# A patch embedding done inside the rounds of a two-layer selective scan, instead of in a stage ahead of them

## What was changed

The embedding stage and its product in DRAM are gone. The scan stage loads each group's pixels itself, twice over: 96 partitions hold the 3 x 16 pixel rows of a patch at the left and, shifted by eight pixels, at the right half of the patch. ScalarE copies a group's columns into eight blocks of 429 (VectorE for the first two groups); TensorE multiplies them with W in eight products that share the accumulator of the sums, four in each of two rounds; ScalarE takes each half out and GpSimd adds the halves. The embedded group is kept in one of four buffers until the decoder adds it, so it is not loaded again. The sums over the states, which had stood in slots 4 and 6 and in 0 and 2 of the next round, stand in slots 6, 6 and 7 and, for the last two pairs, in slot 1 of the next round, with eight buffers for the weighted states where there were four. The second layer's input has two buffers that take turns, and ScalarE's copy of it for the decoder is gone (its bias is put into the decoder's). W is ordered and turned in the setup.

```diff
--- before.py
+++ after.py
-def embed_patches(nc, x, W, b_tok, pos, identity_ready, ident, proj_dram, stored):
...
-LAG_H, LAG_Y = 1, 4
+LAG_H = 1
+ROWS = CH * PSZ
+HALF_E = PSZ // 2
+PATCHES = G * NPATCH
...
-        h0 = sb("h0", [D, G, L])
-        h0_again = sb("h0_again", [D, G, L])
+        xg = [sb(f"xg{i}", [2 * ROWS, G, PW, PH * PSZ]) for i in range(2)]
+        xc = sb("xc", [2 * ROWS + 2, HALF_E, PATCHES])
+        w_rows = sb("w_rows", [D, CH * PSZ * PSZ])
+        w_order = sb("w_order", [D, HALF_E, 2 * ROWS])
+        w_tok = sb("w_tok", [2 * ROWS + 2, HALF_E, D])
+        h0_half = [sb(f"h0_half{i}", [D, PATCHES]) for i in range(2)]
+        h0 = [sb(f"h0_{i}", [D, G, L]) for i in range(4)]
         h0c = sb("h0c", [D, T])
         sq = sb("sq", [D, T])
         lnv0, lnv = sb("lnv0", [D, T]), sb("lnv", [D, T])
         rstd0 = sb("rstd0", [D, T])
-        hin = [sb(f"hin{i}", [D, T]) for i in range(2)]
-        resid = [sb(f"resid{i}", [D, T]) for i in range(2)]
+        hin0 = sb("hin0", [D, T])
+        hin1 = [sb(f"hin1_{i}", [D, T]) for i in range(2)]
+        hin_of = lambda l, g: hin1[g % 2][:, :] if l else hin0[:, :]
+        resid = sb("resid", [D, T])
...
-        hc = [sb(f"hc{i}", [P, 2, T]) for i in range(RING)]
+        hc = [sb(f"hc{i}", [P, 2, T]) for i in range(PAIRS)]
...
+        def load_images(sp, g):
+            i = g % 2
+            for half in range(2):
+                e0 = HALF_E * half
+                for c in range(CH):
+                    r0 = ROWS * half + PSZ * c
+                    for k in range(G):
+                        sp.dma_start(xg[i][r0:r0 + PSZ, k, :, 0:PH * PSZ - e0],
+                                     x[first_of(g) + k, c, :, e0:].rearrange("(w q) j -> q w j", q=PSZ)).then_inc(x_in[i], 16)
...
+        def copy_first(dve, g):
+            dve.wait_ge(x_in[g % 2], every_image)
+            at_least(dve, embedded, g)
+            for e in range(HALF_E):
+                nc.vector.tensor_copy(xc[0:2 * ROWS, e, :], columns_of(xg[g % 2], e)).then_inc(copied_first, 1)
+        def copy_columns(act, g, es):
+            act.wait_ge(x_in[g % 2], every_image * (g // 2 + 1))
+            for e in es:
+                act.wait_ge(embedded, 2 if g == 2 else part_of(g - 1, e // (HALF_E // 2)) + 1)
+                nc.scalar.activation(xc[0:2 * ROWS, e, :], columns_of(xg[g % 2], e), ACT.Copy).then_inc(copied, 1)
+        def embed(pe, g, half, es):
+            first, last = (0, HALF_E) if half is None else (HALF_E // 2 * half, HALF_E // 2 * (half + 1))
+            for e in es:
+                k = 2 * ROWS + 2 if e == 0 else 2 * ROWS
+                if g < 2:
+                    pe.wait_ge(copied_first, HALF_E * g + e + 1)
+                else:
+                    pe.wait_ge(copied, HALF_E * (g - 2) + e + 1)
+                ins = pe.matmul(y_ps[:, 0:PATCHES], w_tok[0:k, e, :], xc[0:k, e, :],
+                                start=(e == first), stop=(e == last - 1))
+            if es[-1] == last - 1:
+                ins.then_inc(embedded, 1)
+        def part_of(g, half):
+            return g if half is None else 2 * g - 2 + half
+        def take_embedded(act, g, half):
+            m = part_of(g, half)
+            act.wait_ge(embedded, m + 1)
+            if half is None:
+                nc.scalar.activation(patches_of(h0[g]), y_ps[:, 0:PATCHES].rearrange("d (g p) -> d g p", g=G),
+                                     ACT.Copy).then_inc(emb_read, 1)
+            else:
+                at_least(act, h0_made, g - 2)
+                nc.scalar.activation(h0_half[half][:, :], y_ps[:, 0:PATCHES], ACT.Copy).then_inc(emb_read, 1)
+        def add_halves(pool, g):
+            pool.wait_ge(emb_read, parts_done(g))
+            at_least(pool, dec_mm, g - 3)
+            halves = [t[:, :].rearrange("d (g p) -> d g p", g=G) for t in h0_half]
+            nc.gpsimd.tensor_tensor(patches_of(h0[g % 4]), halves[0], halves[1], ALU.add).then_inc(h0_made, 1)
+        def begin_y(pe, l, s, g, parts):
 
             at_least(pe, gelu_made, s)
-            pe.matmul(y_ps[:, 0:T], skip[:, l, :], hin[l][:, :], start=True, stop=False,
+            pe.wait_ge(emb_read, parts)
+            pe.matmul(y_ps[:, 0:T], skip[:, l, :], hin_of(l, g), start=True, stop=False,
                       skip_group_check=True).then_inc(y_begun, 1)
 
...
-                    ins = pe.matmul(y_ps[32 * r:32 * (r + 1), 0:T], gather[:, q, :], hc[i % RING][:, k, :], start=False,
+                    ins = pe.matmul(y_ps[32 * r:32 * (r + 1), 0:T], gather[:, q, :], hc[i][:, k, :], start=False,
...
-            at_least(pool, summed, c - RING + 1)
-            nc.gpsimd.tensor_tensor(hc[r][:, :, :], h[r][:, :, :],
+            at_least(pool, summed, c - PAIRS + 1)
+            nc.gpsimd.tensor_tensor(hc[j][:, :, :], h[r][:, :, :],
...
-        def keep_hin(act, l, g):
-            wait_hin(act, l, g)
-            at_least(act, dec_mm if l else hin_next, g)
-            nc.scalar.activation(resid[l][:, :], hin[l][:, :], ACT.Identity, bias=ln_b[:, l:l + 1]).then_inc(resid_made, 1)
+        def keep_hin(act, g):
+            wait_hin(act, 0, g)
+            at_least(act, hin_next, g)
...
-            pe.wait_ge(resid_made, s + 1)
-            pe.wait_ge(again_in, 16 * G * (g + 1))
+            pe.wait_ge(hin_next, g + 1)
             pe.wait_ge(mm_free, taken)
             pe.matmul(mm, w_dec[:, :], yn[:, :], start=True, stop=False)
-            pe.matmul(mm, w_dec[:, :], resid[1][:, :], start=False, stop=False)
-            pe.matmul(mm, ident[:, :], flat(h0_again), start=False, stop=True).then_inc(dec_mm, 1)
+            pe.matmul(mm, w_dec[:, :], hin_of(1, g), start=False, stop=False)
...
+        def embedded_in(r):
+            g = r // 2 + (2 if r % 2 else 1)
+            return (g, 1 - r % 2) if r and g < ngroup else None
+        COPIES = (((6, (0,)), (7, (1, 2))), ((1, (3,)), (4, (4,)), (6, (5, 6)), (7, (7,))))
+        def copied_in(r, j):
+            g = r // 2 + 2
+            return [(g, es) for slot, es in COPIES[r % 2] if slot == j and g < ngroup]
...
+            def images(g):
+                if g < 4:
+                    sp.wait_ge(copied_first, HALF_E * (g - 1))
+                else:
+                    sp.wait_ge(copied, HALF_E * (g - 3))
+                load_images(sp, g)
...
+                if r == 0:
+                    pe.wait_ge(w_made, 2)
+                    pe.wait_ge(ones_in, 16 * (1 + G))
+                    embed(pe, 0, None, range(HALF_E))
                 for j in range(PAIRS):
                     if pairs is not None:
                         spread_dx(pe, pairs[0], pairs[1], j)
@@ -749,13 +673,13 @@
                             spread_dt(pe, pairs[0], pairs[1], j + 1)
                     if j == PAIRS - 1 and pre is not None:
                         spread_dt(pe, pre[0], pre[1], 0)
-                    if pairs is not None and j % 2 == 0:
-                        if j >= LAG_Y:
-                            if j == LAG_Y:
-                                begin_y(pe, pairs[0], pairs[1])
-                            sum_two(pe, pairs[1], j - LAG_Y)
-                        elif post is not None:
-                            sum_two(pe, post[1], PAIRS - LAG_Y + j)
+                    if pairs is not None and j == 6:
+                        begin_y(pe, *pairs, parts_before_y(emb))
+                        sum_two(pe, pairs[1], 0)
+                    if pairs is not None and j == 7:
+                        sum_two(pe, pairs[1], 4)
+                    if post is not None and j == 1:
+                        sum_two(pe, post[1], 6)
...
                     if here("dec", j, post):
                         post1_pe_dec(pe, post[1], post[2], at["dec"])
+                    if pairs is not None and j == 6:
+                        sum_two(pe, pairs[1], 2)
+                    if r == 0 and j == 3:
+                        pe.wait_ge(emb_read, 1)
+                        embed(pe, 1, None, range(HALF_E))
+                    if emb is not None and j in (3, 4):
+                        if j == 3 and post is not None:
+                            pe.wait_ge(gelu_made, post[1] + 1)
+                        if r == 1 and j == 3:
+                            pe.wait_ge(emb_read, 2)
+                        first, n = HALF_E // 2 * emb[1], HALF_E // 4
+                        embed(pe, *emb, range(first + n * (j - 3), first + n * (j - 2)))
...
+                if r == 0:
+                    take_embedded(act, 0, None)
                 for j in range(PAIRS):
                     if pairs is not None and j + 1 < PAIRS:
                         decay(act, pairs[0], pairs[1], j + 1)
                     if j == PAIRS - 1 and pre is not None:
                         decay(act, pre[0], pre[1], 0)
-                    if here("resid", j, pairs):
-                        keep_hin(act, pairs[0], pairs[2])
+                    if r == 0 and j == 5:
```

(118 more changed lines are left out.)

78 lines of the change are left out of this document (45 added, 33 removed).

## The computation

```python
# x [128, 3, 176, 208]; patches of 16 x 16 x 3 pixels, 11 x 13 = 143 of them; D = 128; 2 layers; 16 states
patches = x.reshape(B, C, PW, P1, PH, P2).transpose(0, 2, 4, 3, 5, 1).reshape(B, PW * PH, P1 * P2 * C)
h = concatenate([cls, einsum('bnp,dp->bnd', patches, W) + b], axis=1) + pos_emb
h = concatenate([cls_tok, h], axis=1)                  # 128 images x 145 tokens x 128
# the selective scan; its input is layernorm(h), its output is added to h
for i in range(2):
    A = -exp(A_log[i]); Bm = h_in @ W_B[i] + b_B[i]; Cm = h_in @ W_C[i] + b_C[i]
    dt = softplus(h_in @ W_dt[i] + b_dt[i])
    a = exp(dt[..., None] * A); u = (dt * h_in)[..., None] * Bm[:, :, None, :]
    _, s = associative_scan(_combine, (a, u), axis=1)          # s[t] = a[t] * s[t-1] + u[t]
    y = gelu(einsum('bln,bldn->bld', Cm, s) + D_skip[i] * h_in) @ W_mix[i] + b_mix[i]
    h_in = h_in + (layernorm(y) * ln_g[i] + ln_b[i])
h = h + h_in @ W_dec + b_dec
h = h + ffn(layernorm(h))                              # attention, then one of eight experts for each token
```

## The kernel as it stood

| | |
|---|---|
| time, median of 3 runs | 4031.4 us (4030.71 to 4040.84) |
| profiled execution: its time, its span | 4027.07 us, 4025.4 us |
| granted TensorE clock, mean | 0.948 |
| TensorE matmul busy | 3591.3 us (89%) |
| VectorE busy | 2922.8 us (73%) |
| ScalarE busy | 2536.8 us (63%) |
| GpSimd busy | 2173.0 us (54%) |
| moved by DMA | 175.39 MB |

### One profiled run, no edit

How to read it: one execution, slowest core, us unless ns; L and a number is a source line. 1 busy time by engine, 2 the same in 40 slices (tenths; PEclk the granted TensorE clock), 3 DMA queues, 4 the chain that set the end, 5 groups by cost and what they waited for, 6 DMA issues and landing times. The chain is left out here.

```text
span 4025.4 us, 82509 instructions
## 1 busy us (share of the span) xinstructions
PE 3591.3 (89%) x29335; PEld 1826.9 (45%) x29335; DVE 2922.8 (73%) x4131; ACT 2536.8 (63%) x4741; POOL 2173.0 (54%) x1574
## 2 busy tenths in 40 slices
PE   6995899999999999999999994799999999995998
PEld 4662233333332333333333331466666666664998
DVE  4543899999999999999999993244544444434665
ACT  2432778887787888887878872355555555542554
POOL 0002678888877888888788872023333333323444
PEclk9996999999999999999999995799999999977999
DMA  6531111111111111111111102111111111112332
GB/s 272 235 144 21 10 14 14 14 14 14 14 19 15 15 14 14 14 14 14 14 15 18 15 10 58 34 32 37 44 43 38 38 38 37 33 29 64 94 93 74
DMA packets 480129, 175.39 MB, mean 44 GB/s; under 512 B 403118, under 2 KB 464849, under 8 KB 475504
## 3 DMA queue, kind: packets, MB, share of 16 engines
q1 hardware_dynamic: 458976, 127.30, 15.0%
q0 software_dynamic: 14128, 38.06, 2.6%
q10 hardware_dynamic: 6624, 4.75, 0.4%
HBM read 120.32 MB, written 52.16 MB: 43 GB/s over the span
## 5 line engine op out<-in xcount | busy, mean ns | idle before, releaser
L504 POOL TENSOR_TENSOR hc<-h_ring,c_st 128x870 f32<-128x870 f32 x688 | 1286.3, 1877 | 395.6 <-DVE h_ring L496 323.3
L496 DVE TENSOR_TENSOR_SCAN h_ring<-a,dx_ps 128x870 f32<-128x870 f32 x688 | 1352.8, 1966 | 23.5
L481 ACT ACTIVATE a<-dt_ps,a_neg 128x432 f32<-128x432 f32 x1376 | 778.8, 618 | 159.4 <-PE dt_ps L440 150.2
L440 PE MATMUL dt_ps<-dt,spread 32*128 32x435 f32 x2752 | 831.8, 583 | 0.6 <-POOL dt L564 0.4
L440 PE MATMUL dx_ps<-dtx,spread 32*128 32x435 f32 x2752 | 694.0, 581 | 116.7 <-DVE h_ring L496 116.1
L489 DVE TENSOR_TENSOR dx_ps<-dx_ps,b_st 128x870 f32<-128x870 f32 x688 | 720.6, 1047 | 90.3 <-PE dx_ps L440 88.9
L1272 DVE TENSOR_REDUCE mx<-s_ps 128x4 f32<-128x580 f32 x320 | 243.8, 763 | 514.6 <-PE s_ps L1241 513.4
L440 PEld LDWEIGHTS dx_ps<-dtx,spread 32*128 32x128 f32 x2752 | 208.3, 185 | 587.5 <-DVE h_ring L496 383.1
L1347 POOL TENSOR_TENSOR oT<-o_sb,rec 128x290 f32<-128x290 f32 x128 | 99.8, 802 | 469.0 <-ACT rec L1339 469.0
L471 PE MATMUL y_ps<-hc,gather 128*32 128x435 f32 x2752 | 330.7, 553 | 16.3 <-POOL hc L504 16.3
L440 PEld LDWEIGHTS dt_ps<-dt,spread 32*128 32x128 f32 x2752 | 290.9, 185 | 101.5 <-ACT a L481 97.3
(11 more groups left out here) (289 smaller groups left out, 5925.1 us busy)
## 6 DMA issues: line engine op xcount, KB each, us to landing
slab<-in_x_dram SPq DMA_DIRECT2D x11, 4992.0 KB, 18.1
rows_c<-rows SPq DMA_DIRECT2D x152, 129.0 KB
h<-outb SPq DMA_DIRECT2D x43, 217.5 KB, 2.2
hT<-h SPq DMA_DIRECT2D x32, 290.0 KB, 3.1
h<-proj SPq DMA_DIRECT2D x129, 71.5 KB, 3.9
h_again<-proj SPq DMA_DIRECT2D x129, 71.5 KB, 3.9
proj<-res POOLq DMA_DIRECT2D x11, 832.0 KB, 12.2
hW<-h SPq DMA_DIRECT2D x32, 256.0 KB, 3.4
```

Of the source, the lines that this page charges most:

```text
L440: return pe.matmul(out, spread[32 * r:32 * (r + 1), q, :, :].rearrange("d e n -> d (e n)"), src[32 * r:32 * (r + 1), :], start=True, stop= ...
L481: nc.scalar.activation(a[r][:, k, :, 1:L], dt_ps[:, k, 0:T].rearrange("d (g l) -> d g l", g=G)[:, :, 1:L], ACT.Exp, scale=a_neg[:, l, 4 * ...
L496: nc.vector.tensor_tensor_scan(h[r][:, :, :].rearrange("p k t -> p (k t)"), a[r][:, :, :, :].rearrange("p k g l -> p (k g l)"), u, 0.0, AL ...
L504: nc.gpsimd.tensor_tensor(hc[r][:, :, :], h[r][:, :, :], c_st[l][:, :].rearrange("p (o t) -> p o t", o=1).broadcast_to([P, 2, T]), ALU.mul ...
```

## Expected

VectorE was taken to bound the rounds at 23.8 us each. From 4031 us, 285 were taken off for the head and 43 added for waits, giving 3789; the prediction was 3785 us, range 3735 to 3870.

## Measured

New time over old: 1.0117, so slower.

The kernel takes 4077.9 us (median of four runs, 4065.9 to 4089.8) where the one before takes 4032.9: a ratio of 1.0117, with a 95% interval of 1.0091 to 1.0144. It is slower by 1.2%, and 208 us above the upper end of the range that was given.

The account below looks back on a forecast made before the run.

Parts of the forecast that it names:

- The head: Before the first round: embedding stage removed, about 30 us of loads, copies and products added; first product at about 60 us, saving 285.
- the term for VectorE's waits in the rounds: In the 86 rounds: VectorE waits somewhat for its spread products or decays, 0.5 us a round, 43 us in all.
- crowded with sums: Last slots of a round: sums crowd them, given as a reason for VectorE's waits of 0.5 us a round.
- The size of a copy: ScalarE, each round: four column copies and one accumulator read at 0.53 us, bringing its 19.0 us to 21.4 of 23.8.
- The strongest way to the other side: In the rounds: TensorE becomes the bound, ScalarE's queue behind it, 27.2 us or more a round, 4040 us; slower had 0.03.
- The added products: TensorE, each round: four products with W, two in succession beginning 0.73 us apart, about 3 us.

## Review

### Why the prediction was wrong

The forecast was 3785 us, in a range of 3735 to 3870, with a chance of 0.96 for faster. It came out as 4078 us against 4033, 1.2% slower.

- The head was right. Removing the embedding stage was to take away 285 us; the first product of the rounds was expected at about 60 us and moved from 345.7 to 50.6 us, which is 295 us, and the first scan from 364.7 to 88.5 us, which is 276 us.
- The step that failed is the term for VectorE's waits in the rounds. Each engine's added work was set against VectorE's 23.8 us a round, TensorE and ScalarE were found to fit, and waits of 0.5 us a round, 43 us in all, were added. The rounds became longer by 3.6 us each, 308.5 us in all (from 2107.1 to 2415.6 us). Busy time that fits into a round says nothing of when in the round it stands, on engines that work in a fixed order.
- The main cause is the order of the work on TensorE and ScalarE: VectorE waits for pairs that TensorE spreads too late, in two places of a round, whose eight pairs are numbered 0 to 7. Added up over the whole trace, what stands between the starts of two scans beyond the 2.96 us of one pair grew from 74 to 382 us. Ahead of pairs 4 and 5, behind the wait for the gelu and the products with W, it grew by 220 us (17 to 237); ahead of pairs 7 and 0, behind the sums over the states, by 86 (55 to 141).
- In the first place most of it is ScalarE's column copies. With them cut to 8 of 429 columns, 164.0 of the 308.5 us were back, 163 of them there, and the kernel took 0.9707 of the time of the kernel before. The 57 us that remained there stand, by the trace, behind the products with W at full clock.
- In the second place it is the sums, which the forecast named only as "crowded with sums". Moved into the last slots of a round in the kernel before, with its embedding stage and no embedding in the rounds, they alone lengthened the rounds by 138.8 us and the kernel by 3.2% (4169.5 against 4039.3 us). But only 95 us of that stand ahead of pairs 7 and 0; nearly all the rest, 40 us, is ahead of pair 5, behind products at half clock, and in the kernel after with the copies cut the clock was at 1.00. So 164.0 and 138.8 come near 308.5 in part by luck, and they must not be added up.
- The size of a copy was wrong by three quarters. It was priced at 0.53 us, from a copy of 435 elements out of the accumulators, and took 0.94. With the same number of elements read in runs of neighbours it took 0.57, and the kernel 0.9823 of the time before where the change has 1.0117: the distance between elements alone costs 119 us. With that priced rightly the change would still have been forecast as faster, since the total of ScalarE's work, about 23.0 us a round, would still have fitted into 23.8.
- The place of the copies cost about as much as that, and the two overlap: together they are more than the 165 us that cutting the copies gave. Three of the eight stood ahead of the gelu in ScalarE's queue, TensorE sat idle ahead of the gelu's product, and behind it came two products with W before the next pair was spread, all at half clock; VectorE lost 4.31 us in the pair of rounds shown. With all eight at full size moved to slots 3 to 6 the kernel took 3985.5 us against 4034.4, a ratio of 0.9898: faster than before, with the same work. The gains of nearer elements and of the better place were not tried together.
- TensorE's clock was not in the forecast at all. It had been at 0.99 and fell to 0.94 in the rounds, to half for 130 us in 1000. Here it is a consequence of the copies that makes the waits dearer: with the copies cut it was at 1.00. But it needs no copies: with only the sums moved, in the kernel before, it fell to 0.89. Two useless products of 435 columns ahead of the gelu's product in each round took the ratio from 1.0117 to 1.003, about 35 us, net of what they cost themselves. By the rows the clock's share is larger: in the 4.31 us shown, the gelu's product took 1.82 us where it takes 1.00 at full clock, the two products with W 3.07 where they take 1.61, and the spreading of the pair 1.82 where it takes 1.0, an estimate of 3 us. That the clock can cost that much is shown elsewhere: with the copies cut, cutting the products with W as well took the clock from 1.00 to 0.81 and the kernel from 0.9707 to 0.999, with less to do. How many of the 308.5 us are the clock's stays open.
- The strongest way to the other side had been given as TensorE's work becoming the bound, with rounds of 27.2 us. No row gives that number: 457 of 500 us and the 3 us added make 24.7 a round. The rounds did take 2415.6 / 86 = 28.1 us, and VectorE's waits did end with TensorE's spreading, but in two places of the round and not because TensorE's work was too much in all: with the copies cut, TensorE still stood idle ahead of the gelu's product for 0.85 us.
- The added products did take their 3 us a round as priced, at full clock (two of them 1.61 us; 3.07 at half clock). They were not free where they stand: ahead of pair 4, behind two of them, the time over is 30 us with the copies cut, and 1 us in the kernel before with only the sums moved. The direct test, cutting them to 8 columns, failed as a test: TensorE had less to do, its clock fell to 0.82, and the kernel took 4106.6 us against 4036.9 before. Their whole price stays open between that 29 us and the 57 us above.

### What to carry to other kernels

Before work is moved into a loop whose engines run in a fixed order, lay out one period slot by slot: for each wait of one engine on another, count what the change puts ahead of it in the producer's queue and behind it in the consumer's, and compare this with what the bound engine has in hand (here two buffers, 2.96 us). The total of busy time decides only whether a good order exists. Price a copy by a row with the same access pattern, and treat an experiment that removes TensorE's work with care, since the clock may answer.

### What the runs showed of the hardware

- ScalarE read 429 float32 elements that stand 64 bytes apart in 942 ns, and the same number in runs of 13 neighbours in 566 ns. VectorE's copies of the strided columns took 515 ns. That is 1.20 ns an element, as in its product from the accumulators (1057 ns for 870, 1.21), but no run has VectorE's copy of neighbours to compare:

```profile
L336 ACT ACTIVATE xc<-xg x328: 914/937/997, 86.5 to 2330.2; 96x429 f32<-96x429 f32 x164
L329 DVE COPY xc<-xg x16: 502/515/531, 39.3 to 66.5; 96x429 f32<-96x429 f32 x16
```

  The Trainium skill says, on the page "SBUF — State Buffer" in its note on SBUF cachelines, that an access which crosses to a new 16-byte line pays a penalty. ScalarE's copies agree with this (376 ns more for the distance); no run shows whether VectorE's pay it.
- Less work made TensorE slower, and the kernel with it. With the copies cut, the products with W cut on top took the clock from 1.00 to 0.81 and the kernel from 3911.7 to 4029.3 us. With the copies whole, the granted clock in the rounds was 0.82 with the products cut to 8 columns, 0.94 with them whole, and 0.97 with two useless products more a round. With the copies alone cut, which removed no work of TensorE's but waits ahead of it, it was 1.00.
- The clock can fall behind a wait of 0.85 us in a kernel whose TensorE is shown busy for 461 of 500 us: with only the sums moved it was 0.89, and products behind that wait took 1.82 us for 1.00. With the copies cut the same wait of 0.85 us stands in the trace, and the clock stayed at 1.00; why the one falls and the other does not is open.
